# State-space mixer and routed experts on one core: B to all partitions by DMA, C for two states in one bank, silu as one function in a group on ScalarE

**Profile.** One profiled execution on the slowest core, in us unless ns is written; L12 is line 12 of the kernel. 1 busy time (PEld: TensorE's weight loads), 2 busy tenths in 40 slices (PEclk: granted clock), 3 DMA queues, 4 the chain that ended last, 5 costly groups with the idle time before them and its releaser, 6 DMA issues.

```text
span 1135.1 us, 16674 instructions
## 1 busy us (share of the span) xinstructions
PE 964.5 (85%) x4563; PEld 726.3 (64%) x4563; DVE 929.4 (82%) x1821; ACT 681.9 (60%) x1802; POOL 789.2 (70%) x839
## 2 busy tenths in 40 slices
PE   5688889978798988889888796876699999999990
PEld 5575666756566666666656563534488888878880
DVE  3489999999999999999999999895344677777773
ACT  3585676757657675665756657542266666666661
POOL 2254577878888787887878888787501677766775
PEclk7899999999999999999999998878699999999996
DMA  4599400202111020110201011049466888888883
GB/s 150 191 326 325 144 24 24 62 14 59 33 44 62 19 74 23 54 42 28 79 15 59 10 41 41 28 181 379 144 187 179 252 266 267 266 261 271 267 264 104
DMA packets 104474, 149.21 MB, mean 131 GB/s; under 512 B 14111, under 2 KB 91359, under 8 KB 104127
## 3 DMA queue, kind: packets, MB, share of 16 engines
q1 hardware_dynamic: 87487, 106.35, 29.2%
q0 software_dynamic: 16896, 41.80, 12.8%
HBM read 71.28 MB, written 76.82 MB: 130 GB/s over the span
## 4 chain that ended last, share of the span: by engine, by line
PE 27%; POOL 24%; DVE 18%; issue 18%; ACT 8%; DMA 3%; SPq 1%; POOLq 0%; DVEq 0%; ACTq 0%
PE BC L1007 11%; DVE arena L1408 10%; POOL arena L630 10%; POOL pool_dram L618 5%; PE Y L1001 3%; PE K L1021 3%; PE F L1021 3%; PE Y L842 2%; DVE arena L1420 2%; ACT D L1118 2%; DMA mixer_own<-pool_dram 2%; PE D L1013 1%; POOL gat L686 1%; POOL arena L637 1%; ACT arena L1069 1%
## 5 line engine op out<-in xcount | busy, mean ns | idle before, releaser
L1408 DVE TENSOR_TENSOR_SCAN arena<-D,arena 128x444 f32<-128x444 f32 (+1 forms) x352 | 351.1, 1037 | 13.6 <-ACT D L1118 10.2
L842 PE MATMUL Y<-arena,ident 128*128 128x444 f32 (+1 forms) x704 | 302.8, 558 | 1.6 <-DVE arena L1420 1.6
L686 POOL DMA_INDIRECT gat<-y_dram,slot_all x176 | 174.4, 991 | 125.8 <-DMA y_dram<-mixer_own 70.2
L618 POOL DMA_INDIRECT pool_dram<-hrow,slot_of x176 | 175.4, 997 | 45.6 <-issue 38.6
L630 POOL TENSOR_TENSOR arena<-mixer_own,arena 128x888 f32<-128x888 f32 (+1 forms) x90 | 163.9, 1823 | 53.9 <-ACT arena L1106 52.5
L1118 ACT ACTIVATE D<-mixer_own,aneg 128x216 f32<-128x216 f32 (+1 forms) x384 | 148.5, 427 | 83.7 <-DVE arena L1408 83.5
L1420 DVE TENSOR_TENSOR arena<-arena,BC 128x888 f32<-128x888 f32 (+1 forms) x176 | 184.8, 1050 | 5.4
L1007 PE MATMUL BC<-arena,xt 128*128 x716 | 186.2, 383 | 0.0
L630 POOL TENSOR_TENSOR arena<-arena 128x888 f32<-128x888 f32 x75 | 143.3, 1913 | 54.8 <-ACT arena L1106 53.7
L842 PEld LDWEIGHTS Y<-arena,ident 128*128 128x128 f32 x704 | 126.9, 199 | 75.3 <-issue 70.5
L1118 ACT ACTIVATE D<-arena,aneg 128x216 f32<-128x216 f32 x320 | 126.9, 437 | 71.8 <-DVE arena L1408 71.8
(11 more groups left out here) (232 smaller groups left out, 1647.6 us busy)
## 6 DMA issues: line engine op xcount, KB each, us to landing
mixer_own<-pool_dram SPq DMA_DIRECT2D x179, 144.0 KB, 3.7
y_dram<-mixer_own SPq DMA_DIRECT2D x179, 128.0 KB
pool_dram<-filler SPq DMA_DIRECT2D x5, 4176.0 KB, 31.8
arena<-in_experts_dram SPq DMA_DIRECT2D x1, 7680.0 KB, 23.8
arena<-in_x_dram SPq DMA_DIRECT2D x10, 648.0 KB, 4.0
pool_dram<-filler SPq DMA_DIRECT2D x1, 4896.0 KB, 35.2
arena<-in_experts_dram SPq DMA_DIRECT2D x1, 4608.0 KB, 17.1
pool_dram<-hrow,slot_of POOLq DMA_INDIRECT x176, 2.7
```

What stands on the lines that cost most here:

```text
L618: nc.gpsimd.indirect_dma_start(out=pool_rows, out_offset=bass.IndirectOffsetOnAxis(ap=slot_of[q][0:r, b, k:k + 1], axis=0), in_=hrow[q][0: ...
L686: nc.gpsimd.indirect_dma_start(out=gat[0:r, k, b, :], out_offset=None, in_=y_rows[0:(blocks_by(t) - k) * P, :], in_offset=bass.IndirectOff ...
L842: mm = nc.tensor.matmul(Y[j][:, 0:w], ident[:], read[g % 3][:, j * w:(j + 1) * w], start=(s == 0), stop=(s == STATES - 1), skip_group_chec ...
L1408: nc.vector.tensor_tensor_scan(state[g % 2][:, lo:hi], D[b][:, 0:hi - lo], drive[g % DRIVES][:, lo:hi], 0.0, ALU.mult, ALU.add).then_inc(s ...
```

**Starting point.**

- time, median of 3 runs: 1133.35 us (1132.94 to 1133.45)
- the profiled execution: its time, its span: 1137.01 us, 1135.1 us
- mean granted TensorE clock: 0.945 of full speed
- busy: TensorE, VectorE, GpSimd, ScalarE: 964.5, 929.4, 789.2, 681.9 us
- scans on VectorE (L1408): 352 of 1037 ns, 13.6 us idle before them
- products with C on VectorE (L1420): 176 of 1050 ns, 5.4 us idle before them
- products with B on GpSimd (L630): 165 of 1823 or 1913 ns, 108.7 us idle before them
- spread of B's and C's rows on TensorE (L824): 352 matmuls, 62.7 us
- silu's products in the expert stage, first of two (L1672): 179, 51.5 us

**Reference program.**

```python
def attn(x):                                   # 64 x 37 x 256, d_inner 512, 16 states
    x_d, z = split(x @ W_in.T)                 # 512 columns each
    x_d = silu(causal_conv4(x_d) + conv_b)
    dt_raw, B, C = split(x_d @ W_x.T)          # 1, 16, 16 columns
    delta = softplus(dt_raw * W_dt + b_dt)
    # for each token: h = exp(delta * A) * h + (delta * x_d) * B ;  y = sum over states of h * C
    y = (y + D * x_d) * silu(z)
    return y @ W_out.T

def ffn(x):                                    # 32 experts of width 128, 8 for each row
    scores = sigmoid(x @ gate_w.T)             # best 4 of 8 groups, best 8 experts, weights normalised
    out = sum over chosen e of w_e * ((silu(x @ Wg_e.T) * (x @ Wu_e.T)) @ Wd_e.T)
    return out + (silu(x @ Sg.T) * (x @ Su.T)) @ Sd.T

h = layernorm(h + attn(h)); h = layernorm(h + ffn(h))
```

**Change tried.**

- ScalarE uses its Silu function in place of tanh. The raw values of z and of half the convolution are copied out of PSUM first, z for the tile ahead, and the silus of one tile of the loop stand together at state 8, followed by a load of the table with exp and ln. VectorE's products for silu and the factors of 0.5 go.
- B's 16 rows are copied once a tile to SBUF (float32), sent to DRAM, and read back in two parts by all 128 partitions, on ScalarE's DMA queue. ScalarE's copy of each row goes. GpSimd's product waits for the part and for its buffer.
- TensorE spreads C's rows alone, those of two states into one PSUM bank, every other step.
- On VectorE, pieces of the softplus, the shared expert and the router stand at other places.

```diff
-DRIVES, B_ROWS = 4, 4
+DRIVES = 4
+B_PARTS = (0, 8, 16)
+        b_row = gat[:].rearrange("p k b d -> p (k b d)")[:, 0:STATES * N].rearrange("p (s n) -> p s n", s=STATES)
+        b_flat = sb("b_flat", [STATES, N])
 # GpSimd, drives(g)
-                pool.wait_ge(b_copied, pooled(g + 1))
+                for q in range(2):
+                    if s == max(B_PARTS[q], 1):
+                        pool.wait_ge(b_in[q], 16 * (i + 1))
                 if g >= DRIVES:
                     pool.wait_ge(scan_done, 2 * (g - DRIVES + 1))
-                                        b_row[pooled(g) % B_ROWS][:, None, 0:width(i)].broadcast_to([P, KI, width(i)]), ALU.mult
+                                        b_row[:, s:s + 1, 0:width(i)].broadcast_to([P, KI, width(i)]), ALU.mult
 # TensorE, spread(g): C of states g and g + 1
-                for j, state_ in ((0, g + 1), (1, g)):
-                        mm = nc.tensor.matmul(BC[g % 2][:, j * N:j * N + w], sel[:, STATES * j + s, :], bc_rows[i % 2][:, 0:w],
+                if g >= 4:
+                    pe.wait_ge(read_done, g - 2)
+                for j in range(2):
+                    mm = nc.tensor.matmul(BC[g // 2 % 2][:, j * N:j * N + w], sel[:, STATES + s + j, :], bc_rows[i % 2][:, 0:w],
 # TensorE: project_z(i, ...) at states 12 and 14 becomes project_z(n, ...), the tile ahead
 # ScalarE
+            def take_conv(n):
+                nc.scalar.activation(cut(x2[n % 2], n)[:, 0:2, :], pair(F, n), ACT.Copy).then_inc(conv_taken, 1)
+            def silu_conv(n):
+                act.wait_ge(conv_done, KI * n + 4)
+                nc.scalar.activation(cut(x2[n % 2], n)[:, 2:4, :], pair(F, n), ACT.Silu).then_inc(x2_done, 1)
+                nc.scalar.activation(cut(x2[n % 2], n)[:, 0:2, :], cut(x2[n % 2], n)[:, 0:2, :], ACT.Silu).then_inc(x2_done, 1)
+            def take_z(n, b):
+                nc.scalar.activation(cut(z_raw, n)[:, 2 * b:2 * b + 2, :], pair(K, n), ACT.Copy).then_inc(z_taken, 1)
+            def silu_z(i):
+                nc.scalar.activation(cut(z2, i), cut(z_raw, i), ACT.Silu).then_inc(z2_done, 1)
+            def send_b(n):
+                nc.scalar.dma_start(b_all[:, 0:width(n)], b_flat[:, 0:width(n)]).then_inc(b_sent, 16)
+            def load_b(n, q):
+                act.wait_ge(b_sent, 16 * (n + 1))
+                nc.scalar.dma_start(b_row[:, lo:hi, 0:w], b_all[None, lo:hi, 0:w].broadcast_to([P, hi - lo, w])).then_inc(b_in[q], 16)
-            def copy_b(g):
-                act.wait_ge(bc_done, g + 1)
-                nc.scalar.activation(b_row[pooled(g) % B_ROWS][:, 0:w], BC[(g - 1) % 2][:, 0:w], ACT.Copy).then_inc(b_copied, 1)
 # ScalarE, pieces(i, s)
-                if back and s == (7 if mix else 9):
+                if back and s == (8 if mix else 9):
                     shared_gate(t)
                 if front and s == 8:
-                    tanh_conv(n, 1)
+                    silu_conv(n)
+                if mix and s == 8:
+                    silu_z(i)
+                if mix and s == 8:
+                    nc.scalar.preload_act_table_set("natural_log_exp_and_others")
+                if front and s == 10:
+                    send_b(n)
 ...
+                    load_b(n, 0)      # state 11; load_b(n, 1) at state 15
 # VectorE
-                nc.vector.scalar_tensor_tensor(cut(x2[n % 2], n)[:, 2 * b:2 * b + 2, :], cut(half_tanh, n)[:, 2 * b:2 * b + 2, :], 1.0,
-                                               pair(F, n), ALU.add, ALU.mult).then_inc(x2_done, 1)
-                nc.vector.scalar_tensor_tensor(cut(z2, i)[:, 2 * b:2 * b + 2, :], cut(tanh_z, i)[:, 2 * b:2 * b + 2, :], 1.0,
-                                               pair(K, i), ALU.add, ALU.mult).then_inc(z2_done, 1)
-                nc.vector.scalar_tensor_tensor(act_s[:, 0:w], tanh_s[:, 0:w], 1.0, K[:, 0:w], ALU.add,
-                                               ALU.mult).then_inc(shared_act, 1)
-                nc.vector.scalar_tensor_tensor(act_g[b % 2][:], tanh_g[b % 2][:], 1.0, PG[b % 2][:, 0:HID], ALU.add,
-                                               ALU.mult).then_inc(g_act, 1)
+                nc.vector.tensor_tensor(hid[b % 2][:], silu_g[b % 2][:], PG[b % 2][:, HID:2 * HID], ALU.mult).then_inc(hid_done, 1)
 # VectorE, reads(g)
-                elif by_pool(g + 1):
-                    dve.wait_ge(b_copied, pooled(g + 2))
-                if g >= 3 and s < 4:
+                dve.wait_ge(bc_done, g // 2 + 1)
+                if g >= 3:
                     dve.wait_ge(y_added, g - 2)
```

More of the change, by code:

```diff
@@ L110, in build @@
 def build(nc, x, w_tok, b_tok, cls_tok, pos, w_in_x, w_in_z, conv_w, conv_b, w_x, w_dt, b_dt, a_log, d_par, w_out,
-          gate_w, experts, shared, out, pool_rows, y_rows, bases):
+          gate_w, experts, shared, out, pool_rows, y_rows, bases, b_all):
     with ExitStack() as ctx:
@@ L135, in build @@
         dtw = carve(KI * P).rearrange("p (c d) -> p c d", c=KI)
-        half_tanh, soft, small, series = (carve(KI * N) for _ in range(4))
+        logs, soft, small, series = (carve(KI * N) for _ in range(4))
         x2 = [carve(KI * N) for _ in range(2)]
@@ L144, in build @@
         read = [carve(KI * N) for _ in range(3)]
-        b_row = [carve(N) for _ in range(B_ROWS)]
         assert taken[0] <= ARENA
@@ L180, in build @@
         mixer_own = sb("mixer_own", [P, 5, KI * N])
-        tanh_z, z2, gated, delta_even, du_even = (mixer_own[:, n] for n in range(5))
+        z_raw, z2, gated, delta_even, du_even = (mixer_own[:, n] for n in range(5))
         delta, du = [delta_even, delta_odd], [du_even, du_odd]
@@ L194, in build @@
         h1t = sb("h1t", [P, KM * N])
-        tanh_s = sb("tanh_s", [P, N])
-        act_s = sb("act_s", [P, N])
+        silu_s = sb("silu_s", [P, N])
         hid_s = sb("hid_s", [P, N])
@@ L250, in build @@
         xt = [sb(f"xt{q}", [P, DM]) for q in range(2)]
-        tanh_g = [sb(f"tanh_g{q}", [P, HID]) for q in range(2)]
-        act_g = [sb(f"act_g{q}", [P, HID]) for q in range(2)]
+        silu_g = [sb(f"silu_g{q}", [P, HID]) for q in range(2)]
         hid = [sb(f"hid{q}", [P, HID]) for q in range(2)]
@@ L293, in build @@
         conv_done = sem("conv_done")
-        conv_tanh = sem("conv_tanh")
+        conv_taken = sem("conv_taken")
         x2_done = sem("x2_done")
@@ L308, in build @@
         bc_done = sem("bc_done")
-        b_copied = sem("b_copied")
+        b_taken = sem("b_taken")
+        b_sent = sem("b_sent")
+        b_in = [sem(f"b_in{q}") for q in range(2)]
         decay_done = sem("decay_done")
@@ L317, in build @@
         z_done = sem("z_done")
-        z_tanh = sem("z_tanh")
+        z_taken = sem("z_taken")
         z2_done = sem("z2_done")
@@ L366, in build @@
         gu_done = sem("gu_done")
-        g_tanh = sem("g_tanh")
-        g_act = sem("g_act")
+        g_silu = sem("g_silu")
         hid_done = sem("hid_done")
@@ L743, in project_x @@
                 else:
-                    pe.wait_ge(x2_done, 2 * n + 1)
+                    pe.wait_ge(conv_taken, n + 1)
                 if n == 0:
@@ L789, in project_bc, with project_z @@
                 mm.then_inc(rows_done, 1)
-            def project_z(i, b):
+            def project_z(n, b):
                 if b == 1:
-                    pe.wait_ge(z2_done, 2 * i + 1)
+                    pe.wait_ge(z_taken, 2 * n + 1)
                 else:
-                    if i > 0:
-                        pe.wait_ge(rank_taken, i)
-                    else:
+                    if n > 1:
+                        pe.wait_ge(rank_taken, n - 1)
+                    if n == 0:
                         pe.wait_ge(mixer_in, 16 * len(MIXER_LOADS))
-                    if i + 1 < TILES:
-                        pe.wait_ge(bc_split, SPLITS * (i + 1) + 2)
-                w = width(i)
+                    pe.wait_ge(bc_split, SPLITS * n + 2)
+                w = width(n)
                 for c in range(2):
@@ L810, in spread @@
             def spread(g):
-                if (g + 1) % STATES == 0 and g + 1 < STATES * TILES:
-                    pe.wait_ge(bc_split, SPLITS * ((g + 1) // STATES + 1))
-                    if g < 0:
+                i, s = divmod(g, STATES)
+                if s == 0:
+                    pe.wait_ge(bc_split, SPLITS * (i + 1))
+                    if g == 0:
                         pe.wait_ge(sel_done, 1)
[L816 to L819, removed]
-                for j, state_ in ((0, g + 1), (1, g)):
-                    if 0 <= state_ < STATES * TILES:
-                        i, s = divmod(state_, STATES)
-                        w = width(i)
-                        mm = nc.tensor.matmul(BC[g % 2][:, j * N:j * N + w], sel[:, STATES * j + s, :], bc_rows[i % 2][:, 0:w],
-                                              start=True, stop=True)
+                if g >= 4:
+                    pe.wait_ge(read_done, g - 2)
+                w = width(i)
+                for j in range(2):
```

(98 more changed lines are left out.)

82 lines of the change are left out of this document (28 added, 54 removed).

**Effect.** Run time went up by 3.2%.

| | before | after |
|---|---|---|
| time, median | 1133.26 us | 1169.62 us |
| span of the profiled execution | 1135.1 us | 1164.4 us |
| first scan starts | 48.4 us | 48.0 us |
| last scan starts | 772.0 us | 802.2 us |
| first to last weight load of the experts' first product | 806.3 to 1105.4 us | 837.3 to 1135.8 us |

The changed kernel is slower: ratio 1.0318, 95% interval 1.0307 to 1.033. The start is as it was, the expert stage is as long as it was (298.5 against 299.1 us), and the mixer is 30.6 us longer from its first scan to its last (754.2 against 723.6 us).

A forecast was written before the change was run, and what follows sets the result against it. The prediction took VectorE to set the mixer's pace (62.70 of 65.00 us busy) and TensorE to bound the expert stage. It summed 1133 - 27 - 4 + 5 = 1107 us, with a range of 1097 to 1122 us.

The forecast's parts named there:

- the sum over VectorE: In the mixer, silu products leave VectorE: z 12.2 us, convolution 11.0 us, shared expert's first 4.1 us; 27 us, all on the path.
- the scans and reads stay: In the mixer, VectorE's scans and reads were taken to remain while 27 us of silu products went.
- 4 us of waits: Over the mixer, perhaps 0.5 us of waits a tile were expected to go as well, 4 us in all.
- The way to a slower end that the forecast named: ScalarE waits at state 8 or 11, decays come late: 4 us a tile, 1145 us; slower end of any kind 0.13.
- The expert stage gained nothing: In the expert stage, no gain: TensorE is busy 298.87 of 335 us, and the VectorE products removed were off the path.
- ScalarE's group of silus at state 8: In each mixer tile, activations bunched at state 8 make a block of about 5 us, while VectorE has the router's work.
- The 5 us set aside for B's first trip to DRAM: Before the first scan, B's two transfers in a row and a table load, partly hidden behind the softplus, cost 5 us.

**Why the prediction was wrong.**

The forecast was 1107 us, and the kernel took 1169.6 us, slower where faster was expected.

**The main cause** is that GpSimd's products, no longer held back by ScalarE's copies of B, meet VectorE operations that have two inputs in SBUF, or are a tensor_scalar on SBUF, and these stand still until the product ends. In the changed kernel 26 of 30 calls of three small router operations took 1.1 to 2.6 us in place of some 0.2 us, and each ended within 0.1 us of a product's end. The router's three, the last step of the split of B's and C's rows, VectorE's own product for state 0 and the softplus's maximum together took 48.6 us of VectorE's time in ten tiles before and 103.2 us after: 54.6 us more, on the engine that sets the pace (busy 62.35 of 65 us from 375 to 440 us). Holding each product until the scan of two states earlier, with nothing else of the change undone, brought the time from 1169.6 to 1140.3 us. Giving the kernel before free products and nothing else (they multiplied by a constant row, so that none had to wait for B) brought it from 1133.9 to 1153.8 us. The changed kernel with the wait put back and three more, so that no product meets the operations still stretched, took 1116.3 us, 17.5 us less than the kernel before.

**The step that failed** is the sum over VectorE: it took work away (27 us) and kept every other duration as the rows before had it ("the scans and reads stay"), and it counted on 4 us of waits going as well. VectorE's idle time from the first scan to the last rose by 4.4 us instead (31.3 to 35.7 us), and its busy time rose by 26.2 us (692.3 to 718.6 us) where it was to fall by 27. The scans and reads did stay (scan 1056 ns before and 1057 ns after in the median). What changed was the operations that the sum did not list, wsum from 209 to 2057 ns first of all. The way to a slower end that the forecast named was another one: decays late from ScalarE, 4 us a tile over ten tiles (which makes 1147 us, not the 1145 stated). Over the whole run scans waited 12.6 us for decays after and 10.2 us before, so that did not happen. The forecast gave a slower end a chance of 0.13, and the slower end came by a mechanism that it did not have.

**The hint was in the profile before.** The softplus's maximum took 2472 to 2647 ns on 888 elements, and VectorE's next operation of the same form and size took 1136 ns. Here the difference was waiting that the profile books as work: without a GpSimd product beside it the maximum took 1122 ns. The Trainium skill, page "SBUF — State Buffer", section "Who interferes with whom", says that a VectorE instruction with two SBUF inputs contends with a GpSimd instruction that reads SBUF. It says the same of VectorE's two-port modes, which tensor_scalar can enter: whoever issues first keeps the shared ports for the whole instruction, and the other is fully blocked. The traces agree on which operations stand still, and for how long: the 26 stretched calls end with a product, while scans and products with C, with one input in PSUM, keep their 1.06 and 1.08 us. On the order they do not agree as recorded: 17 of the 26 calls began 0.2 to 0.6 us ahead of the recorded start of the product that they ended with, and waited all the same.

**B's way to the engines had a price of its own.** VectorE's product for state 0 read B from PSUM (1054 ns) and now reads it from SBUF. It takes 1963 ns, and 2489 ns in the kernel with one wait put back. Where a wait holds GpSimd's product until it is done, it takes 1073 ns. The traffic itself costs nothing that shows: with B loaded for two tiles only, the time was 1167.8 us.

**What held.** VectorE set the pace. The saving is real: from the first scan to the last, VectorE was busy 26.2 us longer while the six groups took 54.6 us more, so some 28 us of other work went. The products for silu outside the experts took 30.3 us in the whole run before (13.1, 13.1 and 4.1 us), of which the forecast counted 27. With GpSimd multiplying only two of the four chunks from the third tile on, in both kernels, the changed one was 26.6 us faster (1133.15 against 1106.58 us, the latter from one execution). The expert stage gained nothing from the 51.5 us that left VectorE there (299.1 to 298.5 us).

ScalarE's group of silus at state 8 delayed nothing that shows. The 5 us set aside for B's first trip to DRAM were not needed: the first scan started at 48.0 us, and at 48.4 us before. Not foreseen was a wait of VectorE for ScalarE at the first step of the split, where ScalarE now copies B first: 8.3 us in the ten wide tiles, 2.1 us before. Stretching 54.6, savings 27 to 30, this wait 6.2 and 3.6 us less waiting at the softplus come to 27 to 30 us, beside 29.3 us between the two profiled spans. The medians differ by 36.4 us: the profiled execution before took 3.8 us more than its median and the one after 3.4 us less, which is how far executions of one kernel differ here; why, the runs do not show.

**What to carry to other kernels.**

When VectorE and GpSimd both work on SBUF, a wait of GpSimd that looks like lost time can be what keeps it out of VectorE's way: here, taking it away cost 20 us in the kernel before. Before taking such a wait away, list the VectorE operations with two SBUF inputs and the tensor_scalar ones on SBUF, and see which product each will meet; look for equal shapes with unequal durations. If VectorE sets the pace, place GpSimd's products beside the operations that read PSUM, and check what GpSimd then delivers late (14.6 us of waits for the softplus's series with all four waits in).

**What the runs showed of the hardware.**

The blocked stretch can be longer than the product. In the changed kernel wsum began at 419.94 us, 0.63 us ahead of the product that it ended with, in the middle of GpSimd's indirect DMA instruction (419.61 to 420.55 us), and took 2.58 us. With GpSimd's product held until the scan of two states earlier, wsum began at 410.93 us in the middle of such an instruction too (410.27 to 411.21 us), with no product right behind it, and took 0.25 us. The other calls bear this out. In the changed kernel 17 calls of gmask, masked and wsum began inside such an instruction, 0.2 to 0.6 us ahead of its end, with a product starting 0.02 us behind that end, and all 17 stood still. One call of wsum had 1.27 us between the two and took its 0.17 us, and one call of the operation chosen began 0.91 us ahead of the end and escaped with 0.20 us. So the indirect DMA instruction alone did not block, but its later part with a product right behind it did; how this comes about the runs do not show.

Not every operation that reads SBUF alone is touched. Starting inside a running product of the kernel before, one-input operations on SBUF kept their durations: the reciprocal (8 times, 0.55 us), the reduction (8 times, 0.22 us), the replacing step (0.15 us). So did those with an input in PSUM, the product with C (some 50 times, 1.08 us) first of all. Stretched were tensor_scalar (gmask: 8 times in the changed kernel, 1.54 to 1.89 us, and once before, 1.56 us) and operations with two SBUF inputs (masked: once before, 1.24 us).

It goes both ways: in the kernel with four waits that keep the products apart, a GpSimd operation on 128 x 32 numbers took 1.12 us and the next 0.98 us while VectorE did two operations of 1.15 and 1.08 us with two SBUF inputs, and others of that size took 0.25 to 0.3 us once these were over.
